# Cell scan: retrieval in two column strips, outer product and values in row strips of 32, 128 columns to a matmul

### Which function is being tuned?

```python
retrieved = einsum('bnij,bnj->bni', S, kn)
delta = v_t - retrieved
outer = delta[..., :, None] * kn[..., None, :]
S_upd = tanh(beta_t[..., None] * S + outer)
S_new = (1.0 - w) * S + w * S_upd
Sq = einsum('bnij,bj->bni', S_new, q_t)
out_t = einsum('bn,bnd->bd', sm, Sq * (Sq * sigmoid(Sq)))
```

### What does the change do?

Each of the three matmuls becomes two of 128 columns, one for each group x. `read` uses 32 weight columns and writes 32 PSUM partitions, at partition 0 for x = 0 and 32 for x = 1. The outer product and the values are separated: the values (rows 64 to 95 and 96 to 127) are multiplied ahead of the wait for `dm`, the retrieval rows (0 to 31 and 32 to 63) behind it, each with 32 contraction rows; between them TensorE waits on a semaphore that the last matmul of the values raises. Per half step there are 8 matmuls instead of 3. PSUM tile psP takes two banks for a half, one for each x, and ScalarE reads both in one instruction. `dm` and the mask shrink to 128 columns, and `take_read` works on 64 partitions x 128 columns instead of 40 x 256.

```diff
--- before.py
+++ after.py
@@ -1935,7 +1935,7 @@
         sm = out.sb("sm", [P, NT, BL])
         knqT = out.sb("knqT", [P, 4, BL + 1, T + 1])
         lhs2 = out.sb("lhs2", [P, 2, CH, 2, P])
-        dm = out.sb("dm", [P, 2, CH, 2, 256])
+        dm = out.sb("dm", [P, 2, CH, 2, P])
         cell_prepare(nc, name, X, ident, a, sm, knqT, lhs2, dm, kn_dram, v_dram, gate_dram)
         cell_scan(nc, name, ident, a, knqT, lhs2, dm, kn_dram, v_dram, gate_dram, sq_dram)
         cell_output(nc, name, X, ident, a, sm, sq_dram)
@@ -2163,19 +2163,19 @@
     FR = BL * NS + 2 * BL
     CH = 8
     NCH = T // CH
-    ROWS, VAL, DEEP, WIDE, Q = 40, 64, 104, 72, 5
+    STRIP, VAL, PART, Q = 32, 64, 20, 5
     with nc.cleanup_on_exit(), ExitStack() as ctx:
         st = Stage(nc, ctx, name + "s")
         gate = st.sb("gate", [P, 2, CH, 4, FR])
-        lhs1 = [st.sb(f"lhs1_{r}", [P, CH * 2 * ROWS + 32]) for r in range(2)]
+        lhs1 = [st.sb(f"lhs1_{r}", [P, CH * 4 * PART + 12]) for r in range(2)]
         S = st.sb("S", [P, 4, BL * NS])
         decay = st.sb("decay", [P, 4, BL * NS])
         keep = st.sb("keep", [P, 4, BL * NS])
         wt = st.sb("wt", [P, 4, BL * NS])
-        mask = st.sb("mask", [ROWS, 256])
+        mask = st.sb("mask", [2 * STRIP, P])
         own = st.sb("own", [P, 4])
         psR = [st.ps(f"psR{h}", [P, 512]) for h in range(2)]
-        psP = [st.ps(f"psP{h}", [P, 512]) for h in range(2)]
+        psP = [st.ps(f"psP{h}", [P, 2, 512]) for h in range(2)]
         psU = [st.ps(f"psU{h}", [P, 512]) for h in range(2)]
         loaded = st.sem("loaded")
         rows_in = [st.sem(f"rows_in{r}") for r in range(2)]
@@ -2187,6 +2187,7 @@
         dm_ready = [st.sem(f"dm_ready{h}") for h in range(2)]
         decay_ready = [st.sem(f"decay_ready{h}") for h in range(2)]
         pre_ready = [st.sem(f"pre_ready{h}") for h in range(2)]
+        v_added = [st.sem(f"v_added{h}") for h in range(2)]
         u_ready = [st.sem(f"u_ready{h}") for h in range(2)]
         wt_ready = [st.sem(f"wt_ready{h}") for h in range(2)]
         keep_ready = [st.sem(f"keep_ready{h}") for h in range(2)]
@@ -2214,11 +2215,11 @@
                         for b in range(4):
                             src = kn_dram[steps, x:4:2, :, b, :].rearrange("s h n j -> n s h j")
                             for side in range(2):
-                                row = side * VAL + x * 20 + b * Q
+                                row = side * VAL + x * STRIP + b * Q
                                 sp.dma_start(lhs2[row:row + BL, r, :, :, b * NS:(b + 1) * NS], src)\
                                     .then_inc(rows_in[r], 16)
                         for n in range(BL):
-                            row, col = VAL + x * 20 + n, x * 128 + n * NS
+                            row, col = VAL + x * STRIP + n, n * NS
                             sp.dma_start(dm[row:row + 3 * Q + 1:Q, r, :, :, col:col + NS],
                                          v_dram[steps, x:4:2, :, n, :].rearrange("s h b i -> b s h i"))\
                                 .then_inc(rows_in[r], 16)
@@ -2229,9 +2230,9 @@
                         sp.wait_ge(dm_ready[h], k * CH + n)
                     for x in range(2):
                         for h in range(2):
-                            row = x * 20 + BL
+                            row = x * STRIP + BL
                             sp.dma_start(sq_dram[2 * h + x, :, k * CH:k * CH + n],
-                                         dm[row:row + 3 * Q + 1:Q, r, 0:n, h, x * 128:(x + 1) * 128])\
+                                         dm[row:row + 3 * Q + 1:Q, r, 0:n, h])\
                                 .then_inc(sq_out[r], 16)
 
                 sp.dma_start(mask[:], a["a_mask"]).then_inc(loaded, 16)
@@ -2296,7 +2297,7 @@
                     if s == 0 and k > 1:
                         dve.wait_ge(sq_out[k % 2], 16 * OUT_DMAS * (k // 2))
                     dve.wait_ge(r_ready[h], t + 1)
-                    v.tensor_tensor(dm[0:ROWS, k % 2, s, h], psR[h][0:ROWS, 0:256], mask[:], ALU.mult)\
+                    v.tensor_tensor(dm[0:2 * STRIP, k % 2, s, h], psR[h][0:2 * STRIP, 0:P], mask[:], ALU.mult)\
                         .then_inc(dm_ready[h], 1)
 
                 def weigh(t, h):
@@ -2335,7 +2336,8 @@
                 for t in range(T):
                     for h in range(2):
                         act.wait_ge(pre_ready[h], t + 1)
-                        nc.scalar.activation(psU[h][:, 0:256], psP[h][:, 0:256], ACT.Tanh).then_inc(u_ready[h], 1)
+                        nc.scalar.activation(psU[h][:, 0:256].rearrange("p (q f) -> p q f", q=2), psP[h][:, :, 0:P],
+                                             ACT.Tanh).then_inc(u_ready[h], 1)
 
             @block.tensor
             def _(pe):
@@ -2343,21 +2345,29 @@
                     k, s = t // CH, t % CH
                     pe.wait_ge(lhs1_ready, 2 + min(t // CH * CH + CH, T + 1))
                     pe.wait_ge(s_ready[h], t + 1)
-                    at = s * 80 + h * ROWS
-                    nc.tensor.matmul(psR[h][0:WIDE, 0:256], lhs1[k % 2][:, at:at + WIDE],
-                                     half(S, h).rearrange("p q f -> p (q f)"), start=True, stop=True)\
-                        .then_inc(r_ready[h], 1)
+                    for x in range(2):
+                        at = s * 4 * PART + (2 * h + x) * PART
+                        last = nc.tensor.matmul(psR[h][x * STRIP:(x + 1) * STRIP, 0:P],
+                                                lhs1[k % 2][:, at:at + STRIP], S[:, 2 * h + x],
+                                                start=True, stop=True)
+                    last.then_inc(r_ready[h], 1)
 
                 def change(t, h):
                     k, s = t // CH, t % CH
                     pe.wait_ge(decay_ready[h], t + 1)
-                    nc.tensor.matmul(psP[h][:, 0:256], ident[:], half(decay, h).rearrange("p q f -> p (q f)"),
-                                     start=True, stop=False)
+                    for x in range(2):
+                        nc.tensor.matmul(psP[h][:, x, 0:P], ident[:], decay[:, 2 * h + x], start=True, stop=False)
                     if s == 0 and h == 0:
                         pe.wait_ge(rows_in[k % 2], 16 * ROW_DMAS * (k // 2 + 1))
-                    pe.wait_ge(dm_ready[h], t + 1)
-                    nc.tensor.matmul(psP[h][:, 0:256], lhs2[0:DEEP, k % 2, s, h], dm[0:DEEP, k % 2, s, h],
-                                     start=False, stop=True).then_inc(pre_ready[h], 1)
+                    for side in (VAL, 0):
+                        if side == 0:
+                            pe.wait_ge(dm_ready[h], t + 1)
+                            pe.wait_ge(v_added[h], t + 1)
+                        for x in range(2):
+                            rows = slice(side + x * STRIP, side + (x + 1) * STRIP)
+                            last = nc.tensor.matmul(psP[h][:, x, 0:P], lhs2[rows, k % 2, s, h],
+                                                    dm[rows, k % 2, s, h], start=False, stop=side == 0)
+                        last.then_inc(v_added[h] if side else pre_ready[h], 1)
 
                 for t in range(T):
                     for h in range(2):
@@ -2481,12 +2491,9 @@
                                   i[L + "W_q"], i[L + "W_router"]]).T
     a["a_bbeta"] = rows(i[L + "b_beta"].reshape(-1))
     a["a_lower"] = rows(np.tril(np.ones((4, 4), np.float32), -1))
-    mask = np.zeros((2, 4, 5, 2, 4, 32), np.float32)
-    for x in range(2):
-        for n in range(4):
-            mask[x, :, n, x, n] = 1
-        mask[x, :, 4, x] = 1
-    a["a_mask"] = mask.reshape(40, 256)
+    mask = np.zeros((2, 32, 128), np.float32)
+    mask[:, :20] = np.tile(np.concatenate([np.kron(np.eye(4), np.ones((1, 32))), np.ones((1, 128))]), (4, 1))
+    a["a_mask"] = mask.reshape(64, 128)
     a["a_own"] = np.repeat(np.eye(4, dtype=np.float32), 32, axis=0)
     a["a_wout"] = i[L + "W_out"].T
 
```

### Where does the old version spend its time?

One profiled execution on the slowest core, in us unless ns is written; L12 is line 12 of the kernel. 1 busy time (PEld: TensorE's weight loads), 2 busy tenths in 40 slices (PEclk: granted clock), 3 DMA queues, 4 the chain that ended last, 5 costly groups with the idle time before them and its releaser, 6 DMA issues. The chain is left out here.

```text
span 3682.6 us, 52617 instructions
## 1 busy us (share of the span) xinstructions
PE 2585.1 (70%) x18246; PEld 1759.9 (48%) x18246; DVE 1986.5 (54%) x4350; ACT 1080.3 (29%) x1867; POOL 1113.3 (30%) x1833
## 2 busy tenths in 40 slices
PE   5588888888885679999966499604766577504766
PEld 2344444444443446666544377304655255204655
DVE  5577777777775356666333556392111476392111
ACT  4111111111112335555423256201111266201111
POOL 1334334333332311111012400103443554103443
PEclk9899999999996879999988689655555599755555
DMA  2434333333321000000000000102332100103332
GB/s 82 95 82 82 82 82 82 82 82 82 81 57 36 9 1 2 2 2 2 2 6 12 6 3 4 47 0 66 66 67 43 36 4 4 47 0 66 66 68 41
DMA packets 228844, 154.68 MB, mean 42 GB/s; under 512 B 119164, under 2 KB 218772, under 8 KB 224532
## 3 DMA queue, kind: packets, MB, share of 16 engines
q1 hardware_dynamic: 203286, 135.06, 16.3%
q0 software_dynamic: 16896, 12.60, 2.5%
q10 hardware_dynamic: 8448, 4.20, 0.4%
HBM read 127.57 MB, written 23.21 MB: 41 GB/s over the span
## 5 line engine op out<-in xcount | busy, mean ns | idle before, releaser
L2266 POOL TENSOR_TENSOR cell1s_keep<-cell1s_S,cell1s_gate 128x256 f32<-128x256 f32 x512 | 315.3, 616 | 617.7 <-DVE cell1s_decay L2291 617.7
L2359 PE MATMUL cell1s_psP<-cell_dm,cell_lhs 104*128 104x256 f32 x1024 | 358.2, 431 | 200.5 <-DVE cell_dm L2299 193.6
L2338 ACT ACTIVATE cell1s_psU<-cell1s_psP 128x256 f32<-128x256 f32 x512 | 188.4, 368 | 838.4 <-PE cell1s_psP L2359 838.4
L2359 PEld LDWEIGHTS cell1s_psP<-cell_dm,cell_lhs 104*128 104x128 f32 x1024 | 152.9, 188 | 405.5 <-DVE cell_dm L2299 371.8
L2305 DVE TENSOR_TENSOR cell1s_wt<-cell1s_psU,cell1s_gate 128x256 f32<-128x256 f32 x512 | 217.4, 425 | 215.2 <-ACT cell1s_psU L2338 215.2
L2347 PE MATMUL cell1s_psR<-cell1s_S,cell1s_lhs 128*72 128x256 f32 x1028 | 308.4, 381 | 15.7 <-POOL cell1s_lhs L2259 14.4
L2354 PE MATMUL cell1s_psP<-cell1s_decay,ident 128*128 128x256 f32 x1024 | 305.4, 380 | 8.3 <-DVE cell1s_decay L2291 8.3
L782 DVE TENSOR_REDUCE cluster_nmax<-cluster_psQ 128x2 f32<-128x512 f32 x256 | 165.0, 687 | 160.4 <-PE cluster_psQ L973 159.5
L2291 DVE TENSOR_TENSOR cell1s_decay<-cell1s_S,cell1s_gate 128x256 f32<-128x256 f32 x512 | 217.4, 425 | 32.9 <-DMA cell1s_gate<-cell_gate 13.0
L2354 PEld LDWEIGHTS cell1s_psP<-cell1s_decay,ident 128*128 128x128 f32 x1024 | 188.9, 188 | 65.9 <-DVE cell1s_decay L2291 14.6
L2299 DVE TENSOR_TENSOR cell_dm<-cell1s_psR,cell1s_mask 40x256 f32<-40x256 f32 x514 | 208.4, 405 | 1.0 <-PE cell1s_psR L2347 0.9
(11 more groups left out here) (477 smaller groups left out, 5541.2 us busy)
## 6 DMA issues: line engine op xcount, KB each, us to landing
cell1s_gate<-cell_gate SPq DMA_DIRECT2D x128, 544.0 KB, 8.6
moe6e_w<-in_m_w SPq DMA_DIRECT2D x48, 256.0 KB, 2.7
moe8e_w<-in_m_w SPq DMA_DIRECT2D x48, 256.0 KB, 2.7
cell_lhs<-cell_kn SPq DMA_DIRECT2D x512, 8.0 KB
cell_dm<-cell_v SPq DMA_DIRECT2D x256, 8.0 KB
moe6e_w<-in_m_w SPq DMA_DIRECT2D x48, 64.0 KB, 2.5
moe8e_w<-in_m_w SPq DMA_DIRECT2D x48, 64.0 KB, 2.5
cell_v<-cell1p_raw SPq DMA_DIRECT2D x8, 256.0 KB, 2.5
```

The costliest lines, as they stand in the source:

```text
L2266: g.tensor_tensor(half(keep, h).rearrange("p q (n i) -> p q n i", n=BL), half(S, h).rearrange("p q (n i) -> p q n i", n=BL), om.unsqueeze( ...
L2338: nc.scalar.activation(psU[h][:, 0:256], psP[h][:, 0:256], ACT.Tanh).then_inc(u_ready[h], 1)
L2359: nc.tensor.matmul(psP[h][:, 0:256], lhs2[0:DEEP, k % 2, s, h], dm[0:DEEP, k % 2, s, h], start=False, stop=True).then_inc(pre_ready[h], 1)
```

### How long did it take before?

| | |
|---|---|
| time, median of 3 | 3681.97 us (3681.46 to 3689.34) |
| the profiled execution: its own time, its span | 3684.76 us, 3682.6 us |
| PE busy, PE weight loads busy, over the span | 2585.1 us (70%), 1759.9 us (48%) |
| DVE, ACT, POOL busy, over the span | 1986.5, 1080.3, 1113.3 us |
| 210 to 1210 us (nearly all scan): PE, PE weight loads, DVE busy; granted clock | 778.11, 475.82, 745.20 us; 0.97 of full speed |
| L2299 `take_read`, 40x256, x514 | 208.4 us busy, mean 405 ns |
| L782, a VectorE reduction of 128x512 in PSUM, another layer | mean 687 ns |
| L2359 weight loads x1024, 104x128 | mean 188 ns; 371.8 us idle before, ended by `take_read` |

### Faster or slower?

Slower: a run takes 20.4% more time than it did.

The changed kernel takes 4433.7 us (median of 4 runs, 4430.04 to 4435.88) against 3681.87 us (median of 4): a ratio of 1.2035 (95% interval 1.2014 to 1.2056), 752 us more. The profiled execution has a span of 4430.3 us. The forecast was 3610 us, 3515 to 3750.

The account below looks back on a forecast made before the run. TensorE was to bound the scan: twelve strip matmuls at 0.08 us and four at 0.12 make 1.44, plus 0.17 tail and 0.19 load, 1.80; 512 half steps instead of 1.94 save 72 us: 3610 us, range 3515 to 3750.

Parts of the forecast that it names:

- paces read in other layers of the trace: TensorE in the scan: a recorded 128-column matmul was taken as 0.08 us in row strips, 0.12 in the whole array.
- slow case: Scan: strips of a pair don't overlap, sixteen matmuls at 0.12 us and the tail make 2.09 us a half step, 3759 us.
- TensorE as the new limit: Scan: TensorE, with sixteen recorded matmuls for six, needs 1.80 us a half step and replaces the masking loop, then 1.78.
- values with their landing: TensorE before the outer product: the values' strip matmuls at 0.08 us each plus a 0.17 us tail, 0.49 in all.
- The masking: VectorE in the scan loop: 128 columns fewer at 1.1 ns a column save about 0.14 us of its 0.41.

### Why was the prediction wrong?

The main cause of the 752 us is TensorE's clock: with outer product and values in row strips of 32 the whole scan runs at a granted clock of 0.50 (1.2 GHz). The kernel before began its scan at that level too, but left it at about 130 us, with its matmuls following one another since 124.2 us, and stayed at 1.00 (2.4 GHz). With bursts of dense matmuls put into the changed kernel, its half step was 2.05 us while the clock was at 1.00 and 3.41 us at 0.50; before it was 1.94. Over 512 half steps the clock is (3.41 - 2.05) x 512 = 696 us, and the work (2.05 - 1.94) x 512 = 56 us, 752 together: with the clock at 1.00, 56 us would remain. The shares depend on the order in which they are taken. At 0.50 the kernel before took 2.58 us a half step, so that the low clock alone would have cost it about (2.58 - 1.94) x 512 = 328 us, an estimate from one period; the added work, 0.11 us a half step at 1.00, is 0.83 us (3.41 - 2.58) at 0.50.

- **The step that failed.** The prediction added up TensorE's matmuls at paces read in other layers of the trace, 0.08 us in strips and 0.12 in the whole array, and so took it, without a reason given, that the scan would go on at the clock it had. It named no case in which the scan does not get 1.00; its slow case, strips that don't overlap, ended at 3759 us.
- **That it is the row strips** is shown by taking the change apart, one run each. Pieces of 128 columns without any strip: 3688 us, clock 1.00. Retrieval in column strips alone: 3683 us, 1.00. Values as a whole-array group of their own with the wait: 3783 us, 1.00. Row strips alone, retrieval whole: 4540 us, 0.50. One group of row strips instead of two, without the wait and with the retrieval's two matmuls left out: 3952 us, 0.50.
- **Busy is not what the clock followed.** PE was busy 95% of the changed scan, and 100% with one group of row strips, at 0.50; it was busy 80% at 1.00 before. The Trainium skill, "TensorE: Matmul & The Clock Gate", Part 1, has the default throttled and activity releasing it. Read as matmul busy time, the trace does not agree; by that reading the changed scan would run at 1.00, and the kernel would end near 3682 + 56 = 3738 us, an estimate from the sums above.
- **What of the row strips does it stays open.** Alternating strips with whole-array matmuls is not enough: with the retrieval alone in column strips they alternate in every half step, at 1.00. Nor do row strips always bring the clock down: another layer of the same program, whose scores lie in row strips of 32 (16 or 17 rows of each used), ran 155 us of the changed kernel at 1.00, PE busy 98%. But it, too, began at 0.50, with PE busy 94%, mostly in row strips and whole-array matmuls. The two windows' rows (the window, its length, busy us and count of PE, weight loads, DVE, ACT and POOL, granted clock, DMA share, GB/s):

```profile
2860.00:2895.00 35.00, 32.97 (x248) 24.65 (x250) 13.75 (x26) 10.11 (x15) 0.00 (x0) 0.50 0.01 2
2895.00:3050.00 155.00, 151.81 (x3004) 121.83 (x3000) 94.68 (x209) 107.44 (x157) 0.00 (x0) 1.00 0.02 4
```

  Its matmuls are at the faster pace from 2895.4 us on, right behind the layer's first group of 32 column-strip matmuls, which began at 2893.78; from there on whole-array and column-strip matmuls run between the row strips. Whether taller strips or four at a time would have raised the clock in the scan was not tried.
- **TensorE as the new limit** was right, its sum too small: 1.80 us a half step forecast, 2.05 measured at 1.00. Retrieval 0.34 (0.32 forecast), identity 0.64 (0.48), values with their landing 0.65 (0.49), outer product 0.42 (0.51). The 0.08 us for a row strip is the busy time of a group that alternates with a second one in its own layer, and so no pace of a lone pair (on the timeline after the change two of each start every 0.11 us): the four of the outer product took 0.42 us in the scan at 1.00, 0.105 each. Strips of a pair do overlap: four recorded matmuls take 0.49 us in row strips and 0.71 in the whole array, both at 1.00. But at each change of strip shape the next group's weights are loaded only when the last matmul is all but through, 0.07 us ahead of its end, where the kernel before loads them 0.34 us ahead. The Trainium skill, "TensorEngine Tiling (Array Packing)", Key Properties, says that changing the tiling mode drains the engine; the trace agrees, in these numbers.
- **The masking**, forecast to shorten with its columns, was right: 0.27 us for 0.41 (0.14 saved, as forecast). It bought nothing, since TensorE became the limit.

### What carries over to other kernels?

Before a pace from one stage is used in another, look at the granted clock that the stage had, and ask whether the changed stream of matmuls will still get it; 0.50 in place of 1.00 cost the changed kernel 696 us here, the added work at 1.00 only 56. A pace read where many strips follow each other does not carry over to a chain that changes shape with nearly every group and loses the early weight loads at each change. When a kernel is slower and its matmul engine busier, read the clock column first, and part clock from work by forcing the clock up for a stretch and timing one period at both levels.

### What did the runs show of the hardware?

- The same stream of matmuls can run at either level: behind eight equal bursts of dense matmuls the changed scan kept 1.00 for between 9 and 76 us and then fell to 0.50 with the stream unchanged; behind the first it was 70 us, from 187 to 257, with no gap between TensorE's matmuls longer than 0.16 us. Without bursts it stayed at 0.50 from 126 to 1860 us.
- A TensorE without an idle moment can stay at the low level: with one group of row strips PE was busy 600.00 of 600 us at 0.50.
- Doubling the number of matmuls and weight loads at half the columns each, whole-array, cost nothing: weight loads were busy 432 us of 600 instead of 293, and 3688.38 us stood against 3689.44.
